# Last graph attention: transposes and value products of one TensorE stream, in groups or side by side

### What is the reference?

```python
xw = x @ W
e = leaky_relu((xw @ a_src)[src] + (xw @ a_dst)[dst], 0.2)
m = segment_max(e, dst, num_segments=n)
ex = exp(e - m[dst])
s = segment_sum(ex, dst, num_segments=n)
alpha = ex / (s[dst] + 1e-16)
agg = segment_sum(alpha[:, None] * xw[src], dst, num_segments=n)
```

### What does the change do?

The four functions of the stream become one. A call of `turn_beside` takes one transpose group and one product group, waits for both at its head, and then issues one transpose, one product, one transpose, and so on until both are through. Products now follow their transposes by two groups; before, by one.

```diff
-        for j in range(NT + 1):
-            for u in range(len(TURNS)):
-                if j < NT:
-                    self.turn(pe, j, u)
-                if u < 1:
-                    if j > 0:
-                        self.weigh(pe, j - 1, len(TURNS) - 1)
-                elif j < NT:
-                    self.weigh(pe, j, u - 1)
+        self.turn_beside(pe, 0, 0, None, None)
+        self.turn_beside(pe, 0, 1, None, None)
+        for j in range(NT):
+            self.turn_beside(pe, j, 2, j, 0)
+            self.turn_beside(pe, j, 3, j, 1)
+            self.turn_beside(pe, j + 1, 0, j, 2)
+            self.turn_beside(pe, j + 1, 1, j, 3)
...
+    def turn_beside(self, pe, j, u, jw, uw):
+
+        t = None if jw is None else SUMS + jw
+        turns = TURNS[u] if j < NT else 0
+        weighed = 0 if jw is None else TURNS[uw]
+        if weighed:
+            if uw == 0:
+                if jw >= 2:
+                    pe.wait_ge(self.s_norm, jw - 1)
+                else:
+                    pe.wait_ge(*self.sum_read(t - 2))
+            if jw == 0 and uw == 0:
+                pe.wait_ge(self.AC[2].sem, NT * self.AC[2].n)
+            pe.wait_ge(self.s_copy, jw * len(TURNS) + uw + 1)
+        if turns:
+            if u == 0 or self.e_part[u] != self.e_part[u - 1]:
+                pe.wait_ge(self.s_prob, j * NE + self.e_part[u] + 1)
+            n = j * len(TURNS) + u
+            if n >= 2:
+                pe.wait_ge(self.s_copy, n - 1)
+        for i in range(max(turns, weighed)):
+            if i < turns:
+                a = self.a_row[u] + i
+                m = self.nc.tensor.transpose(self.p_t[u % 2][:, i * P:(i + 1) * P], self.sm[j % 2][:, a * P:(a + 1) * P], self.ident[:, :])
+                if i == turns - 1:
+                    m.then_inc(self.s_t, 1)
+            if i < weighed:
+                a = self.a_row[uw] + i
+                m = self.nc.tensor.matmul(self.acc[t % 2][:, 0:D], self.sm[jw % 2][:, a * P:(a + 1) * P], self.v3[:, a, :], start=a == 0, stop=a == NT - 1)
+                if i == weighed - 1:
+                    m.then_inc(self.s_pv, 1)
```

### What does the profiler show before the change?

How to read it: one execution, slowest core, us unless ns; L and a number is a source line. 1 busy time by engine, 2 the same in 40 slices (tenths; PEclk the granted TensorE clock), 3 DMA queues, 4 the chain that set the end, 5 groups by cost and what they waited for, 6 DMA issues and landing times. The chain is left out here.

```text
span 3525.5 us, 66964 instructions
## 1 busy us (share of the span) xinstructions
PE 3362.0 (95%) x25814; PEld 2547.4 (72%) x25815; DVE 2607.5 (74%) x4799; ACT 2040.3 (58%) x3740; POOL 638.6 (18%) x602
## 2 busy tenths in 40 slices
PE   5999989999999999997999999999899999999998
PEld 3655556666776667766777777777688888878887
DVE  8999986666666666656999999999599443236665
ACT  2555556666666667665999999999211111115454
POOL 1000000111111111111245236666100100000000
PEclk9999999999999999998999999999999999999999
DMA  2555573333333333336333533333666565553341
GB/s 78 216 220 223 204 248 139 95 100 100 100 100 100 112 104 109 100 107 178 108 113 112 192 109 106 132 106 113 219 221 222 194 213 190 206 208 143 132 150 58
DMA packets 178026, 518.18 MB, mean 147 GB/s; under 512 B 54865, under 2 KB 140790, under 8 KB 144342
## 3 DMA queue, kind: packets, MB, share of 16 engines
q1 hardware_dynamic: 174822, 509.73, 41.6%
q10 hardware_dynamic: 1904, 3.81, 0.3%
q0 software_dynamic: 1024, 0.82, 0.1%
HBM read 353.04 MB, written 161.12 MB: 146 GB/s over the span
## 5 line engine op out<-in xcount | busy, mean ns | idle before, releaser
L1160 ACT ACTIVATE a_sm<-a_p_t 128x1024 f32<-128x1024 f32 (+1 forms) x800 | 669.1, 836 | 386.1 <-PE a_p_t L1096 373.8
L1096 PE MATMUL a_p_t<-ident,a_sm 128*128 128x128 f32 x5000 | 703.1, 280 | 35.0 <-ACT a_sm L1160 21.4
L1154 ACT ACTIVATE a_sm<-a_sm,a_negm 128x1024 f32<-128x1024 f32 (+2 forms) x600 | 702.8, 1171 | 49.4 <-DVE a_negm L1217 49.2
L1110 PE MATMUL a_p_o<-a_sm,a_v 128*64 128x128 f32 x10000 | 700.3, 279 | 18.5 <-ACT a_sumT L1167 17.8
L1096 PEld LDWEIGHTS a_p_t<-ident,a_sm 128*128 128x128 f32 x5000 | 560.7, 143 | 212.7 <-issue 192.5
L1110 PEld LDWEIGHTS a_p_o<-a_sm,a_v 128*64 128x64 f32 x10000 | 555.7, 137 | 197.6 <-issue 107.1
L1246 DVE CUSTOM_DVE_ANT_0 a_sm<-a_p_s,sh_rows 128x400 f32<-128x400 f32 x790 | 421.9, 571 | 347.1 <-PE a_p_s L1080 328.9
L1080 PE MATMUL a_p_s<-sh_wide,sh_q 64*128 64x400 f32 x1580 | 391.9, 552 | 11.1 <-DVE a_twice L1309 6.8
L1267 DVE SCALAR_TENSOR_TENSOR a_sm<-sh_wide,sh_al 128x3125 f32<-128x3125 f32 x100 | 346.9, 3469 | 4.6 <-PEq L55 2.6
L1277 DVE CUSTOM_DVE_ANT_0 a_sm<-a_sm,sh_rows 128x3125 f32<-128x3125 f32 x100 | 348.5, 3485 | 1.0
L2285 PE MATMUL t_acc<-t_v,t_sm 128*128 128x256 f32 x1250 | 286.6, 381 | 0.0
(11 more groups left out here) (316 smaller groups left out, 4817.6 us busy)
## 6 DMA issues: line engine op xcount, KB each, us to landing
sh_rows<-d_full SPq DMA_DIRECT2D x67, 1600.0 KB, 7.0
sh_ct<-d_ct SPq DMA_DIRECT2D x50, 1600.0 KB, 6.7
d_ct<-sh_wide SPq DMA_DIRECT2D x25, 1600.0 KB, 5.3
d_full<-sh_rows SPq DMA_DIRECT2D x25, 1600.0 KB, 6.1
t_third<-d_ct SPq DMA_DIRECT2D x25, 1600.0 KB, 6.7
d_logs<-sh_rows SPq DMA_DIRECT2D x23, 1664.0 KB, 6.9
sh_rows<-d_logs SPq DMA_DIRECT2D x23, 1664.0 KB
t_mask<-d_full SPq DMA_DIRECT2D x8, 1600.0 KB, 7.0
```

Source lines behind the costliest of these rows:

```text
L1096: m = nc.tensor.transpose(p_t[u % 2][:, i * P:(i + 1) * P], sm[buf][:, a * P:(a + 1) * P], ident[:, :])
L1110: m = nc.tensor.matmul(p_o[r:r + HD, 0:P], v[:, a, (p * heads + h) * HD:(p * heads + h + 1) * HD], sm[buf][:, a * P:(a + 1) * P], start=a ...
L1154: nc.scalar.activation(sm[buf][:, c], sm[buf][:, c], ACT.Exp, bias=negm[:, buf:buf + 1], accum_out=parts[:, buf, e:e + 1]).then_inc(s_prob, 1)
L1160: nc.scalar.activation(sm[buf][:, a_row[u] * P:a_row[u + 1] * P], p_t[u % 2][:, 0:turns[u] * P], ACT.Copy).then_inc(s_copy, 1)
```

### How long did it take before?

| what | before |
|---|---|
| median of three runs | 3523.02 us (3519.8 to 3533.54) |
| the profiled execution: its time, its span | 3527.24 us, 3525.5 us |
| TensorE (PE) busy, whole kernel | 3362.0 us, 95% |
| TensorE busy from 3300 to 3400 us, inside the last attention | 100.00 of 100.00 us |
| VectorE busy there | 68.67 us |
| ScalarE busy there | 51.34 us |
| granted TensorE clock there | 1.00 |
| products with the values (L2285), 1250 instructions | 286.6 us busy |
| transposes (L2270), 625 instructions | 85.9 us busy |

### What was expected?

TensorE was taken to bound the last attention (13.67 us a block); a net 0.75 to 0.87 us times 24 blocks, 18 to 21 us, plus about 1 us at the first block, gave 3544 us, range 3533 to 3554.

### What happened to the run time?

Slower: a run takes 0.52% more time than it did.

| what | before | after |
|---|---|---|
| median | 3523.24 us (3519.8 to 3533.54, four runs) | 3545.77 us (3543.03 to 3547.36, four runs) |
| ratio, 95% interval | | 1.0052 [1.004, 1.0065] |
| the profiled execution: its span | 3525.5 us | 3544.8 us |
| last attention: first transposes to the end of the span | 3525.5 - 3173.49 = 352.0 us | 3544.8 - 3169.81 = 375.0 us |
| one block of it | 13.67 us | 14.56 us |

The changed kernel is 22.5 us slower, and the last attention alone is 23.0 us longer; the rest of the kernel did not change. Its start moves by 11 us between the profiled executions of this study (3167.10 to 3178.51 us from the span's start), so the length of the last attention shows more than a span does.

The account below looks back on a forecast made before the run.

Parts of the forecast that it names:

- TensorE bounds the stage: Last attention: TensorE sets the time, one block taking 13.67 us, of which 25 pairs are 13.53.
- the side by side order can neither cost nor win in the pairs: Last attention, TensorE: alternating transposes (0.109 us each) and products (0.43) takes as long in the pairs as groups did.
- the stall is 2.17 us less 1.30, so 0.87 us: TensorE at third transposes: exponential ready 2.17 us after first group, only 1.30 of work between; 0.87 us stall per block.
- an estimate of 0.14 us: Time assumed from the third exponential being done until TensorE goes on, part of the 2.17 us.
- the 0.14 us a block: Last attention: time left for changing over between groups; at most this in each of 25 blocks, 3.5 us, could be won.
- 18 to 21 us: Last attention: total loss from the stall less changeovers that go away, 0.75 to 0.87 us times 24 blocks.
- about 1 for the first block: First block: about 1 us more, since products there also wait for the third exponential.
- the likeliest case of the forecast (0.62): Whole kernel: slower by over 0.5%, chance 0.62; within 0.5% had 0.35, faster by over 0.5% 0.03.
- VectorE's chain stays just inside the longer block: Last attention: VectorE's rectifying, masking and maximum should just fit in the longer block; no size given.
- The other side: If the third exponential were ready in time, waits cost nothing and changeovers go: 3519 us; no chance of its own given.

### Why was the prediction right, and which terms were off?

| variant | a block | last attention |
|---|---|---|
| before | 13.67 us | 352.0 us |
| the change | 14.56 us | 375.0 us |
| the change, third exponential made before the first copy | 13.96 us | 358.8 us |
| the change, VectorE's work in two pieces, the first released early | 14.56 us | 375.0 us |
| the change with both edits | 13.57 us | 349.8 us |
| products two groups behind as in the change, but transposes and products in whole groups | 14.68 us | 378.1 us |
| the same with VectorE's work in two pieces | 13.54 us | 352.1 us |

The main cause of the slower kernel (3545.77 us after 3523.24) is one wait per block of the last attention: TensorE stands about 1.00 us at its third group of transposes until ScalarE's third exponential is done. ScalarE makes that exponential only behind the copy of the first transposes; the change stretches those transposes over a group of eight pairs, so the copy starts late, and it leaves just 1.31 us of other work between that group and the wait. With the exponential made before the copy, and nothing else changed, this wait vanished and a block fell from 14.56 to 13.96 us.

- That TensorE bounds the stage and the side by side order can neither cost nor win in the pairs: held. A pair took 0.543 us in the changed kernel, 0.54 as the sum of its parts before, and with both waits removed the same instruction order took 13.57 us a block with TensorE busy throughout (whole groups without a wait: 13.54). The weight load of each transpose starts while the products ahead of it still run (a load from 3255.44 to 3255.58, the transpose at 3255.65). The Trainium skill, "TensorE: Matmul & The Clock Gate", section "Architectural detail: the array is 16× 32×32, not 1× 128×128", says that TensorE's queue can pull weight loads ahead of matmuls in flight; by that rule, too, the loads of the mixed order stay hidden, and the trace agrees with the 0.543 us.
- That the stall is 2.17 us less 1.30, so 0.87 us: right in kind, short by 0.13. By the trace of the changed kernel the first group ends at 3303.15, the copy starts 0.20 us after its last transpose, copy and exponential take 2.26 us to 3305.18, all as forecast. The mis-sized term is the release: an estimate of 0.14 us, measured 0.28 (3305.18 to 3305.46), so 2.31 us against 1.31. The nearest row before, 0.14 us from the end of the first copy to the product behind it (3258.53 to 3258.67), is of another wait, and in whole groups the same exponential let its transposes go after 0.05 us. The Trainium skill, "Perfetto Trace Analysis", section "DVE / Act Engine Instruction (TENSOR_ADD, Activation, etc)", says that the profile's slice ends before the semaphore update has reached the other engines; that fits a gap behind the slice, but its size is from the trace.
- That the 0.14 us a block is the price of changing over between groups, and is given back side by side: right in size, wrong in kind. 14.56 less 1.00 is 13.56, against 13.67 before, and 25 pairs at 0.543 are 13.58. But before, the 0.14 us lay in one place of the block, where the first products start behind the copy of their transposes (begun at 3257.50, ended at 3258.53):

```profile
3257.73 1.04 PE L2270 MATMUL t_p_t<-ident,t_sm 128*128 128x128 f32 x8
...
3258.67 3.69 PE L2285 MATMUL t_acc<-t_v,t_sm 128*128 128x256 f32 x16
```

  The products follow the eight transposes after 0.94 us in place of 0.87, and take 3.53 us, to 3262.20, in place of 3.46. With transposes and products in whole groups, products two groups behind and VectorE's work in two pieces, TensorE still changes between groups all through the block, and a block took 13.54 us, where 25 pairs without a rest are 13.53. So it is the greater distance of the products from their copy that gives the 0.14 us back, and not the side by side order.
- The sum: 0.89 us more a block, for 24 blocks 21.4, and the first block's own wait of 0.84 us; the last attention grew by 23.0 and the median by 22.5. The forecast was 18 to 21 us and about 1 for the first block. Its upper end, 0.87 us a block, comes this near to 0.89 in part by luck: the release took 0.14 us more than estimated, and the 0.11 us that a block gets back, which 0.87 leaves out, nearly cancel that. That the kernel is slower by over 0.5%, the likeliest case of the forecast (0.62), is true by a hair: the ratio is 1.0052, and its interval, 1.004 to 1.0065, has 1.005 inside.
- That VectorE's chain stays just inside the longer block: held, and nearer than the words tell. With the third exponential out of the way, a block fell by 0.60 us and not by 0.9: TensorE then waited for the next block's first exponential, that for VectorE's maximum (1.27 us a block). Two groups ahead, the last product that reads a tile of scores ends nearer to the next use of that tile, and rectifying, masking and maximum must fit between. With this chain alone shortened, nothing was won (14.56 us); with both cures all of it (13.57).
- The other side, waits that cost nothing and 3519 us: the exponential was not ready in time, so it did not come. With both cures the block did get 0.10 us shorter than before; the medians were 3527.19 and 3527.09 us, so no gain of the time can be told from none.

### What carries over to other kernels?

When two groups of instructions are interleaved on one engine, each of them ends nearly as late as the whole; follow what another engine starts at the end of one of them, in that engine's own program order, up to the next wait. Running further ahead with the same number of buffers takes its slack from the release of the oldest buffer, so look there for the second wait. Two waits of a loop need not add: here curing the one that ended last won only the distance to the next (0.60 of 0.99 us a block), and curing the other alone won nothing, so test them alone and together.

### What did the runs show of the hardware that was not expected?

From the end of the exponential's sum on ScalarE to the recorded start of the transpose that waits for it there were 0.26 us at the third group of the changed kernel (3305.18 to 3305.44), and 0.26 with VectorE's work in two pieces (3313.87 to 3314.13). At the first group of a block they were 0.09 us with the third exponential made early (3314.78 to 3314.87) and 0.06 in whole groups (3305.61 to 3305.67). All wait for an exponential of the same engine, and the third exponential is not what makes the difference. In the first block of the kernel in whole groups the third transposes wait for it too, and start 0.05 us after its sum (3178.54 to 3178.59, at a granted clock of 0.50):

```profile
3178.35 0.19 ACT L2341 ACTIVATION_READ_ACCUMULATOR t_sm<-t_sm,t_negm 128x1 f32 x1
...
3178.59 1.97 PE L2272 MATMUL t_p_t<-ident,t_sm 128*128 128x128 f32 x8 [0.64 <-ACT t_sm L2341]
```

In the first block of the changed kernel it is 0.25 us at the same wait (3174.08 to 3174.33). So the difference lies at the point where TensorE waits. By their code the kernels wait there for two semaphores in whole groups (0.05 and 0.06 us), for three at the first transposes side by side (0.09), and for four or, in the first block, five at the third ones (0.25 and 0.26). No run changed that number alone, so the cause stays open.
